# Routing from the transposed input alone, with the row statistics of the first expert layer taken behind the gathers

## The edit

The transposed pieces get a place of their own each, so that none waits for another, and the rows are no longer read in the head. The router products take 96 columns in place of 10 (those beyond the eight logits are overwritten or unused), and filler matmuls stand between them. The routing keeps only the choice and the slots. The margins of the logits go to a small table in memory. The first two experts are gathered from the input itself and their margins from that table; the input and the margins are copied in memory to the table from which the later experts are gathered. Mean and deviation are taken from gathered rows, the deviation's power on GpSimd; from the second expert of the first layer on, ScalarE normalises in place of VectorE. The combine weights are worked out from a tanh of the margins. The first turn has a form of its own, in which the attention weights are rounded.

```diff
         hbuf, zs, b2s, ro, xb = lend(NH, HW), lend(ST - GA, D), lend(2, D), lend(NRO, ROW), lend(2, D)
+
+        xt_w = KD * 2 * P
+        xt = [lent[:, u * xt_w:(u + 1) * xt_w].rearrange("p (k n) -> p k n", k=KD) for u in range(U)]
...
+        def logits_wide(u, i):
+            a = (2 * (u % TC) + i) * E
+            return bank[6 + u // TC % 2][:, a:a + WIDE]
...
+            def margins(n):
+
+                t0, w = groups(n)
+                sp.wait_ge(rt_pick, picked(n, 2))
+                sp.dma_start(lgt_rows[:, t0:t0 + w, :], dl0[:, t0:t0 + w, :]).then_inc(s_lg, 16)
...
-            keep(2)
+            for n in range(PN):
+                margins(n)
             sp.wait_ge(r_lg, U)
-            sp.dma_start(w2_first, w12[0:P, KD * F:]).then_inc(e_raw2, 16)
-            keep(3)
             for ffn in range(2):
-                sp.wait_ge(s_xg, 16 * (PN, PN + NG)[ffn])
...
+                    sp.wait_ge(s_lg, 16 * PN)
+                    sp.dma_start(w2_first, w12[0:P, KD * F:]).then_inc(e_raw2, 16)
                 biases(Turn(ffn, 0, 1))
                 sp.wait_ge(e_xs[0], 16 * (ST - GA) * (Turn(ffn, 0, 0).n + 1))
                 if ffn == 0:
                     weights1(Turn(0, 0, 1))
+                    for c in range(0, C, 2):
+                        part = slice(TC * c, TC * c + 2 * TC)
+                        sp.dma_start(xl_rows[:, part, 0:D], x_rows[:, part]).then_inc(s_copy, 16)
+                        sp.dma_start(xl_rows[:, part, D:VW], lgt_rows[:, part]).then_inc(s_copy, 16)
+                    weights2(Turn(0, 0, 1), w2_first)
                     sp.wait_ge(p_lo, 1)
-                weights2(Turn(ffn, 0, 1))
+                else:
+                    weights2(Turn(ffn, 0, 1))
                 with sp.Fori(0, E // 2 - 1) as i:
                     for b in range(2):
...
                                           ap=row_idx[0:rows, e * ST + j:e * ST + j + 1], axis=0),
                                       bounds_check=N - 1, oob_is_err=False).then_inc((e_xa if j < GA else e_xs)[b], 16)
+
+            def gather_margins(e, j):
+
+                rows = P if j < ST - 1 else TAIL
+                g_.indirect_dma_start(out=xs[0:rows, e % 2, j, LOG:MEAN], out_offset=None, in_=lgt,
+                                      in_offset=bass.IndirectOffsetOnAxis(
+                                          ap=row_idx[0:rows, e * ST + j:e * ST + j + 1], axis=0),
+                                      bounds_check=N - 1, oob_is_err=False).then_inc(e_lg[e % 2], 16)
+
+            def slots_rstd(e, gi):
+
+                t0, t1 = GROUPS[gi][2:]
+                pool.wait_ge(e_ve, 2 * e + gi + 1)
+                v = xs[:, e % 2, t0:t1, RSTD]
+                g_.tensor_tensor(v, v, half[:, 0:t1 - t0], ALU.pow).then_inc(e_rs, 1)
...
             def results(ffn):
 
                 pool.wait_ge(rt_used, 5 * (ffn + 1))
-                pool.wait_ge(s_xg, 16 * (PN, PN + NG)[ffn])
-                for e in range(EC):
+                if ffn == 1:
+                    pool.wait_ge(s_xg, 16 * NG)
+                if ffn == 0:
+                    for j in range(SURE):
+                        gather(0, 0, j)
+                    slots_rstd(0, 0)
+                    for j in range(SURE, ST):
+                        gather(0, 0, j)
+                    pool.wait_ge(s_lg, 16 * PN)
+                    for j in range(ST // 2):
+                        gather_margins(0, j)
+                    slots_rstd(0, 1)
+                    for j in range(ST // 2, ST):
+                        gather_margins(0, j)
                     for j in range(ST):
-                        gather(ffn, e, j)
+                        gather(0, 1, j)
+                    slots_rstd(1, 0)
+                    for j in range(ST // 2):
+                        gather_margins(1, j)
+                    pool.wait_ge(s_copy, 16 * C)
+                else:
+                    for e in range(EC):
+                        for j in range(ST):
+                            gather(1, e, j)
                 if ffn == 1:
                     pool.wait_ge(s_x2st, 16 * C)
                 first, end = NY * E * ffn, NY * E * (ffn + 1)
                 for y in range(first, end + 2):
                     if y < end:
+                        e, p = y // NY % E, y % NY
+                        if ffn == 0 and p == GA and e + 1 < E:
+                            slots_rstd(e + 1, 1)
+                            if e == 0:
+                                for j in range(ST // 2, ST):
+                                    gather_margins(1, j)
+                        if ffn == 0 and p == SURE and e + EC < E:
+                            slots_rstd(e + EC, 0)
                         scatter(ffn, y)
-                        if y // NY % E + EC < E:
-                            gather(ffn, y // NY % E + EC, y % NY)
+                        if e + EC < E:
+                            gather(ffn, e + EC, p)
...
-            def row_variance(g, c):
-
-                act.wait_ge(r_mn, g + 1)
-                act.wait_ge(s_x[c], 16)
-                for t in range(TC * c, TC * c + TC):
-                    after(act, r_var, variances(c) + t - TC * c)
...
+            credit(act, (e_g, HU), (e_hh, HU), (e_zh, 2 * KD), (e_w1h, KD), (e_w2h, KD), (e_th, 1))
             act.wait_ge(s_const, 2)
-            act.wait_ge(s_conv, 1)
-            for g in range(PN):
-                for c in (2 * g, 2 * g + 1):
-                    if c != C - TWIN:
-                        row_variance(g, c)
-                if 1 <= g <= KD:
...
+            def slots_norm(x, gi):
+
+                b, (t0, t1) = x.b, GROUPS[gi][2:]
+                act.wait_ge(e_sl, 2 * x.g + gi + 1)
+                act.wait_ge(e_tz, ST * x.g + t0)
+                for j in range(t0, t1):
+                    rows = P if j < ST - 1 else TAIL
+                    s_.activation(zs[0:rows, j - t0, :], xs[0:rows, b, j, 0:D], ACT.Identity, bias=slide[0:rows, j:j + 1],
+                                  scale=xs[0:rows, b, j, RSTD:RSTD + 1]).then_inc(e_z, 1)
+
+            def slots_tanh(x):
+
+                act.wait_ge(e_od, x.g + 1)
+                s_.activation(odds[:], odds[:], ACT.Tanh, scale=0.5).then_inc(e_th, 1)
...
+                    if ffn == 0:
+                        slots_norm(y, 1)
+                    w2_hi(y, 1, staged)
                     slots_hi(y, 1)
-                    gelu(y, 0, range(3, 8))
+                    gelu(y, 0, range(3, 6))
+                    if head:
+                        act.wait_ge(p_w, 1)
+                        s_.copy(wqh[:], shifted[:, :, 0:2 * D])
+                        s_.copy(wvh[:, :, 0:D], shifted[:, :, 2 * D:3 * D]).then_inc(p_hi, 1)
+                    if ffn == 0:
+                        slots_tanh(y)
+                    gelu(y, 0, range(6, 8))
...
+            def slots_stats(x, gi):
+
+                b, (t0, t1) = x.b, GROUPS[gi][2:]
+                landed(x, gi)
+                for j in range(t0, t1):
+                    v_.bn_stats(stats[:, j - t0, :], xs[:, b, j, 0:D]).then_inc(e_st, 1)
+                dve.wait_ge(e_st, ST * x.g + t1)
+                dve.sem_inc(e_sd, 1)
+                for j in range(t0, t1):
+                    v_.bn_aggr(xs[:, b, j, MEAN:RSTD + 1], stats[:, j - t0, :]).then_inc(e_ag, 1)
+                dve.wait_ge(e_ag, ST * x.g + t1)
+                v = xs[:, b, t0:t1, RSTD]
+                v_.tensor_scalar(v, v, EPS, None, ALU.add).then_inc(e_ve, 1)
+
+            def slots_slide(x, gi):
+
+                b, (t0, t1) = x.b, GROUPS[gi][2:]
+                dve.wait_ge(e_rs, 2 * x.g + gi + 1)
+                v_.scalar_tensor_tensor(out=slide[:, t0:t1], in0=xs[:, b, t0:t1, MEAN], scalar=-1.0,
+                                        in1=xs[:, b, t0:t1, RSTD], op0=ALU.mult, op1=ALU.mult).then_inc(e_sl, 1)
+
+            def slots_margins(x, table):
+
+                if table:
+                    dve.wait_ge(table[x.b], 16 * ST * (x.n + 1))
+                else:
+                    landed(x, 0)
+                    landed(x, 1)
+                dve.wait_ge(e_rs, 2 * x.g + 2)
+                v_.tensor_tensor(odds[:], xs[:, x.b, :, LOG:MEAN],
+                                 xs[:, x.b, :, RSTD].unsqueeze(2).broadcast_to([P, ST, E]), ALU.mult).then_inc(e_od, 1)
+
+            def slots_weights(x):
+
+
+                dve.wait_ge(e_th, x.g + 1)
+                v_.tensor_scalar(odds[:], odds[:], -1.0, 1.0, ALU.mult, ALU.add).then_inc(e_wt, 1)
+                dve.wait_ge(e_wt, 5 * x.g + 1)
+                v_.reciprocal(odds[:], odds[:]).then_inc(e_wt, 1)
+                dve.wait_ge(e_wt, 5 * x.g + 2)
+                v_.tensor_reduce(total_w[:], odds[:], AX.X, ALU.add).then_inc(e_wt, 1)
+                dve.wait_ge(e_wt, 5 * x.g + 3)
+                v_.tensor_scalar(total_w[:], total_w[:], 4.0, -2.0 * E, ALU.mult, ALU.add).then_inc(e_wt, 1)
+                dve.wait_ge(e_wt, 5 * x.g + 4)
```

(109 more changed lines are left out.)

230 lines of the change are left out of this document (113 added, 117 removed).

## What the kernel has to compute

```python
def ffn(x):                                   # x is layernorm(input)
    logits = x @ wg
    scores = softmax(logits)
    top1 = argmax(scores)
    combine_w = scores[top1]
    rank = position of the token among those of its expert
    valid = rank < capacity                   # int(N / E * 1.25) + 1
    h = gelu(eb @ W1 + b1)                    # eb: rows of one expert
    y = h @ W2 + b2
    return where(valid, y[slot], 0) * combine_w

x = x + 0.5 * ffn(layernorm(x))
x = x + attn(layernorm(x))                    # q * k summed per head, times v, then Wo
x = x + 0.5 * ffn(layernorm(x))
```

## The kernel as it stood

| what | value |
|---|---|
| time, median of 3 runs | 661.41 us |
| the profiled execution, its own time | 661.85 us |
| its span | 660.1 us |
| TensorE matmul busy | 606.1 us, 92% |
| VectorE busy | 433.3 us, 66% |
| ScalarE busy | 418.6 us, 63% |
| GpSimd busy | 275.5 us, 42% |
| moved by DMA | 80.65 MB |

### Its profile

One profiled execution on the slowest core, in us unless ns is written; L12 is line 12 of the kernel. 1 busy time (PEld: TensorE's weight loads), 2 busy tenths in 40 slices (PEclk: granted clock), 3 DMA queues, 4 the chain that ended last, 5 costly groups with the idle time before them and its releaser, 6 DMA issues.

```text
span 660.1 us, 14782 instructions
## 1 busy us (share of the span) xinstructions
PE 606.1 (92%) x4554; PEld 583.1 (88%) x4555; DVE 433.3 (66%) x1100; ACT 418.6 (63%) x943; POOL 275.5 (42%) x279
## 2 busy tenths in 40 slices
PE   7847899999999999978999998689999999999993
PEld 6835899999999999967998897489999999999993
DVE  1565585866767768637788868458575786676841
ACT  1653666767766877636777775287468668576740
POOL 1226324454454761333243422343446465445122
PEclk9997799999999999989999998699999999999997
DMA  9983333325335433137112022332343352433000
GB/s 288 373 324 106 142 98 109 118 101 183 101 103 165 123 114 123 57 90 246 43 56 100 33 100 100 134 118 98 103 162 90 125 174 59 155 113 98 25 19 19
DMA packets 35131, 80.65 MB, mean 122 GB/s; under 512 B 8964, under 2 KB 23436, under 8 KB 29952
## 3 DMA queue, kind: packets, MB, share of 16 engines
q1 hardware_dynamic: 26368, 63.13, 28.9%
q0 software_dynamic: 8704, 16.79, 8.0%
HBM read 61.16 MB, written 23.74 MB: 129 GB/s over the span
## 4 chain that ended last, share of the span: by engine, by line
PE 77%; DVE 8%; ACT 5%; DMA 4%; issue 3%; POOL 1%; DVEq 0%; ACTq 0%; POOLq 0%; SPq 0%
PE bank L1241 23%; PE bank L1242 23%; PE bank L1243 23%; PE bank L1246 4%; ACT shapes L528 2%; DMA xe<-xg,row_idx 1%; DMA xg<-xe 1%; ACT xe L545 1%; PE bank L1256 1%; PE bank L1317 1%; DVE at_lo L844 1%; DMA xg<-xe,row_idx 1%; PE bank L1473 1%; DVE w1l L882 1%; POOL xe L444 0%
## 5 line engine op out<-in xcount | busy, mean ns | idle before, releaser
L545 ACT ACTIVATE xe<-bank,b1s 128x256 f32<-128x256 f32 (+1 forms) x256 | 126.8, 495 | 98.9 <-PE bank L1243 98.3
L917 DVE TENSOR_TENSOR lo_part<-xe,hi_part 128x256 fp32r<-128x256 f32 (+1 forms) x256 | 111.6, 453 | 99.8 <-ACT hi_part L551 99.8
L1241 PE MATMUL bank<-w2h,hi_part 128*128 128x256 f32 (+1 forms) x584 | 165.9, 284 | 0.9 <-DVEq L949 0.9
L1242 PE MATMUL bank<-w2l,hi_part 128*128 128x256 f32 (+1 forms) x584 | 165.1, 283 | 0.0
L1243 PE MATMUL bank<-w2h,lo_part 128*128 128x256 f32 (+1 forms) x584 | 164.6, 282 | 0.0
L1241 PE MATMUL bank<-zth,w1h 128*128 128x256 f32 (+1 forms) x512 | 154.7, 302 | 6.1 <-DVE ztl L908 6.1
L1243 PE MATMUL bank<-zth,w1l 128*128 128x256 f32 (+1 forms) x512 | 153.6, 300 | 0.0
L1242 PE MATMUL bank<-ztl,w1h 128*128 128x256 f32 (+1 forms) x512 | 153.1, 299 | 0.0
L450 POOL DMA_INDIRECT xe<-xg,row_idx x96 | 118.9, 1239 | 41.5 <-issue 28.4
L551 ACT CAST hi_part<-xe 128x256 fp32r<-128x256 f32 (+1 forms) x256 | 110.4, 431 | 12.8 <-ACT xe L545 2.3
L1241 PEld LDWEIGHTS bank<-w2h,hi_part 128*128 128x128 f32 (+1 forms) x584 | 108.8, 186 | 1.9 <-issue 1.1
(11 more groups left out here) (170 smaller groups left out, 1019.3 us busy)
## 6 DMA issues: line engine op xcount, KB each, us to landing
raw<-w SPq DMA_DIRECT2D x31, 1024.0 KB, 5.2
xg<-xe SPq DMA_DIRECT2D x7, 1072.0 KB, 5.1
arena<-x_t SPq DMA_DIRECT2D x16, 256.0 KB, 4.2
xe<-x SPq DMA_DIRECT2D x8, 512.0 KB, 6.0
out<-xe SPq DMA_DIRECT2D x8, 512.0 KB, 2.9
xe<-xg SPq DMA_DIRECT2D x7, 512.0 KB, 6.8
xe<-b SPq DMA_DIRECT2D x16, 128.0 KB, 3.1
xe<-xg,row_idx POOLq DMA_INDIRECT x96, 3.8
```

What stands on the lines that cost most here:

```text
L545: s_.activation(h, bank[2 + i % 4][:, 0:c1 - c0], ACT.Gelu, bias=b1s[:, x.b, f:f + 1]).then_inc(e_g, 1)
L917: v_.tensor_tensor(hl[:, f, c0:c1], hbuf[:, i % NH, 0:c1 - c0], hh[:, f, c0:c1].bitcast(F32), ALU.subtract).then_inc(e_hl, 1)
L1241: t_.matmul(o, ah, bh, start=first, stop=False)
L1242: t_.matmul(o, ah, bl, start=False, stop=False)
```

## Measured

The kernel now needs 1.6% more time.

The changed kernel takes 671.48 us (median of 4 runs, 668.01 to 674.13) where the kernel before takes 660.72 (4 runs, 659.53 to 663.04). The ratio is 1.0163, 95% interval 1.0131 to 1.0196: slower, and 25 us above the forecast of 646. The profiled execution of the changed kernel was its fastest, 668.01 us with a span of 666.0 us, and that of the kernel before took 661.85 us, so the two traces show 6.2 us of the loss and the medians 10.8. A ratio leaves out an execution over 1.5% above the fastest of its kernel; of all the runs here that is one, at 666.32 us, of the ten with the earlier statistics.

The account below looks back on a forecast made before the run. The prediction took the head, before TensorE has expert work, to bound the kernel where the change acts. It summed 661.4 - 21 (head) + 6 (first turn) = 646 us, range 636 to 656.

Parts of the forecast that it names:

- The step that failed: Later turns: TensorE full, VectorE and ScalarE holding 11.73 and 12.43 of 20 us, so moved normalisations and statistics should be hidden.
- The head's gain: Before the first expert product: work leaves the head, router products run faster; first product at about 41 us, 21 us sooner.
- TensorE at half pace: Routing: router records at 221 ns against about 120 elsewhere; probably fast with 96 columns and fillers, otherwise saving about 10 us.
- The head turn's loss: First turn: memory copies ahead of the second expert's weights, GpSimd's wait for them, attention-weight rounding; charged 6 us.
- The low clock: Stretch at 70 to 80 us with granted clock 0.66: should recur earlier at the same cost.
- The slower side: Head and first turn: 96 columns at slow pace, head saves nothing, first turn stalls for copies; about 668 us, slower 0.06.

## Afterwards

### Why the head was forecast rightly and the time was not

**The main cause.** The changed kernel is 10.8 us slower (671.48 against 660.72 us). By the two traces its head, the stretch up to the first expert product, ends 22.1 us sooner, and it is 20.0 us ahead at the first result. The first turn of the expert loop (the head turn) gives back 7.1 us, the six turns behind it 23.2 us, and 4.4 us are regained later. Most of the 23.2 us is the place of the statistics of tiles 2 to 5 of the six that are gathered for the next expert: statistics on VectorE, power on GpSimd, and slide (minus mean times reciprocal deviation) on VectorE, then normalising on ScalarE stand in a row of 6.5 us in front of TensorE's transposes, where one VectorE step of 1.4 us stood. TensorE stood still for 11.8 us of the six turns (0 before), and behind several of these stands its granted clock fell from 1.00 to 0.50 for some microseconds, so that the same matmuls kept it busy 170.0 us in place of 158.6. With the same instructions and only these statistics (and the power that follows them) earlier in the turn, 0.7 us after the step ahead of them began in place of 4.7, the kernel took 658.74 us and the six turns 16.0 us less. With statistics and power left out from the third expert on it took 652.75 us and the six turns were within 1.9 us of the kernel before.

**The step that failed.** The forecast said that the normalisations that go to ScalarE and the statistics that come to VectorE should be hidden, as TensorE was full and the two engines only held 11.73 and 12.43 of 20 us. So the turns behind the head turn were put at nothing, and they cost 23.2 us. That step reads slack from busy shares. The shares were right, and stayed so: in the changed kernel VectorE was busy 29.02 us and ScalarE 29.21 us of 40 at 200 to 240 us, hardly other than before (29.67 and 28.59), while TensorE fell from 40.00 to 35.93 us. VectorE's work did grow, from 112.6 to 127.8 us over the six turns, but with all of that work kept and only its place changed 16.0 of the 23.2 us went. What counted was the length of the new dependent chain against the time between the point where it starts in VectorE's order and the transposes that need its end. The durations were to be had in part from the trace before: the power took 1.1 us with four columns there as a mean and 1.91 at most, and a statistics instruction 0.4 us a tile. The Trainium skill, Perfetto Trace Analysis, section Optimization Strategy, says to find what blocks the gaps of the limiting engine and then to make that dependency start sooner or end faster; by that rule, the trace agrees, as starting the statistics sooner gave 12.7 us.

**The head's gain was right.** The first product was forecast at 41 us and came at 40.11; the row indices at 31 us, and the first gather was issued at 30.28. The router products were forecast at 15.4 us and took 15.4. That TensorE's pace there hangs on what it is given to do was shown: with 8 columns and no fillers the records took 219 ns, the first product came 10.8 us later and the kernel took 683.33 us. The forecast read this as TensorE at half pace. The granted clock does not say so, as it reads 1.00 at 10 to 20 us in both kernels; the spacing of the records does. In the turns a float32 record of 256 columns starts every 0.21 us where the granted clock reads 0.50 and every 0.12 us where it reads 1.00, and the router records took 0.22 us before and 0.12 us after.

**The head turn's loss was right in size, and partly wrong in its reason.** For copies in memory, GpSimd's wait for them and the rounding of the attention weights 6 us were charged, and 7.1 measured. That the sizes agree is in part luck, as TensorE's stands in that turn (7.5 us) were for other things: 5.1 us for tiles normalised on ScalarE and 2.4 us for ScalarE's activations, the latter and 2.7 of the 5.1 right behind the late load told of next. The copies were named first; what held ScalarE for 9.58 us at the end of that turn was the load of the third expert's first weights, queued behind a wait for the rounding of the attention weights. With that load ahead of the wait the kernel took 666.01 us, 5.5 us less, and TensorE stood 2.4 us of the head turn in place of 7.5; but its clock fell there (mean 0.87 in place of 0.99), and the turn was only 1.8 us shorter. No run parts the copies' own cost; ahead of the head turn one gather beside them took 5.59 us to land, on the chain that ended last.

**The low clock did not simply recur earlier at the same cost.** The forecast had the slow stretch at 70 to 80 us (clock 0.66) come earlier and cost the same. In the head it cost less: before, the granted clock was 0.69 and 0.66 at 60 to 80 us, and in the changed kernel it was 0.71 at 50 to 60 us only. In the turns it came anew: the mean over the six turns was 0.95 in place of 1.00, and it read 0.50 behind stands in several of them, as from 148 to 154 us (means of 0.84 at 100 to 120 us and 0.83 at 140 to 160). So the 11.8 us that TensorE stood came with 11.4 us of longer matmuls, and together they cost about twice the length of the gaps. With the statistics earlier both parts shrank together, to 4.6 us of standing and 2.6 us of longer matmuls.

**The slower side.** The named way to a slower kernel, slow and lengthened router products with a saving of nothing in the head and a first turn that stalls for the copies, is not what happened; that its 668 us lie near the measured 671.48 is chance. A slower kernel was given 0.06, which left out that a chain through three engines was being put into every turn.

**What stays open.** The parts do not add. With VectorE normalising alone the kernel took 662.88 us (8.6 us less), with the early statistics alone 658.74 (12.7 less), with the early weights alone 666.01 (5.5 less), and with all three 654.92, where a sum would be 645. The first two shorten or shift the same chain, and the clock differs from run to run beside the gaps (mean over the six turns 0.98, 0.99, 0.96 and 0.98), so a gap taken away gives back more or less than its length. ScalarE's normalising with early statistics and early weights together was not tried; nor was it run what keeps the six turns with the early statistics 7.3 us above those of the kernel before (165.9 against 158.6). Their trace has 4.6 us of standing in them, 4.0 of it for VectorE's low parts of the weights. Nor does a run say where the 4.4 us come from that the changed kernel regains behind these turns.

### What to carry to other kernels

An engine at 60 to 75% busy, as VectorE and ScalarE here, can have room for more work and still none for a longer chain. When an operation is moved or added inside a software pipeline, add up the durations from its first input to the last consumer, hops between engines among them, and set that beside the time the limiting engine has at that place; if it is longer, start it earlier in the program's order before judging the move. Price a gap of TensorE with the lower clock behind it: here 11.8 us of standing came with 11.4 us of slower matmuls. When a load is queued in order behind a wait, ask which later, unrelated load inherits that wait.

### What the runs showed that was not expected

Moving the statistics of four tiles to an earlier place in VectorE's program, and their power in GpSimd's, with no work added or left out, changed the kernel by 12.7 us; more than half of what the turns gained by it was the clock (8.8 of 16.0 us). The normalising on ScalarE, 0.59 us a tile against 0.41 on VectorE, cost almost nothing in the turns once the chain ahead of it was gone (160.5 us against 158.6 for six turns).

A float32 record has two paces at one granted clock. The router records took 219 and 221 ns with 8 and 10 columns and about 120 ns with 96 columns and filler matmuls between them, with the granted clock at 1.00 in both. It is not the width that makes a record fast: in the changed kernel four records of 8 columns behind 16 fillers took 0.51 us, and 1.00 us in the run without fillers; the first 16 fillers themselves took 213 ns each, 24 later ones 122 ns. Whether the fillers alone would hold the pace through narrow router products was not run. The Trainium skill, TensorE: Matmul & The Clock Gate, section Part 1: The HAM clock gate, has the array run at 1.2 or 2.4 GHz by how busy it has been; a factor near two would fit that, and the granted clock of these traces does not show it in the head.

The power on GpSimd took 1.94 us for four columns in the turn shown. In the head of the kernel before the mean of eight such was 1.1 us, and one of them took 1.91 us: the mean alone would have priced the chain 0.8 us short.
